# Normalising both graphs of a pair on VectorE in three of four layers

**Profiler page.** The page is one execution under the profiler, slowest core; times in us unless marked ns, Lnnn a source line. Parts: engine busy times, 40 slices in busy tenths (PEclk is TensorE's granted clock), DMA queues, the critical chain, the costliest instruction groups (busy, mean ns, idle before and its releaser), DMA issues.

```text
span 116.0 us, 1470 instructions; the slowest of 8 cores (108.3 to 116.0 us)
## 1 busy us (share of the span) xinstructions
PE 87.1 (75%) x486; PEld 71.7 (62%) x486; DVE 76.9 (66%) x223; ACT 49.0 (42%) x108; POOL 54.3 (47%) x70
## 2 busy tenths in 40 slices
PE   4913740898884798677879959799999999999200
PEld 4802430785363278274649949698999999899100
DVE  5170029206669899989854999947591099788991
ACT  4010120115427295839499941549930331513400
POOL 2000296370769999496999966730800002002221
PEclk9995555559999999999999999999999999999975
DMA  3587799998100000000000000000000000100103
GB/s 86 137 141 153 133 251 324 336 355 294 37 3 6 0 0 0 0 6 0 0 0 0 6 0 0 0 0 0 6 0 0 0 0 3 45 6 0 45 0 90
DMA packets 6382, 7.14 MB, mean 62 GB/s; under 512 B 483, under 2 KB 5731, under 8 KB 6246
## 3 DMA queue, kind: packets, MB, share of 16 engines
q1 hardware_dynamic: 6374, 7.04, 22.3%
HBM read 6.51 MB, written 0.52 MB: 61 GB/s over the span
## 4 chain that ended last, share of the span: by engine, by line
DVE 32%; PE 30%; DMA 11%; issue 9%; SPq 7%; POOL 6%; ACT 2%; POOLq 1%; DVEq 0%
DMA adj<-in_adj 11%; PE bank L1203 9%; PE bank L1246 8%; DVE shift L733 3%; DVE bn L720 3%; SPq L249 3%; POOL rstd L370 3%; PE bank L1047 3%; DVE stats L724 2%; DVE var_eps L727 2%; PE bank L1033 2%; PE bank L1151 2%; PE bank L1179 2%; DVE room L802 1%; DVE room L785 1%
## 5 line engine op out<-in xcount | busy, mean ns | idle before, releaser
L1203 PE MATMUL bank<-conv_h,w_hi 128*128 128x256 f32 x52 | 15.1, 290 | 1.4 <-DVE conv_l L818 1.4
L376 POOL TENSOR_TENSOR rstd<-var_eps,minus_half 128x2 f32<-128x2 f32 (+1 forms) x5 | 3.2, 640 | 26.1 <-DVE var_eps L928 26.1
L1203 PE MATMUL bank<-conv_l,w_hi 128*128 128x256 f32 x52 | 14.7, 283 | 0.0
L1203 PE MATMUL bank<-conv_h,w_lo 128*128 128x256 f32 x52 | 14.7, 283 | 0.0
L1047 PE MATMUL bank<-adjt,x_in 128*128 128x256 f32 x16 | 7.6, 643 | 9.2 <-DMA x_in<-in_x 4.8
L370 POOL TENSOR_TENSOR rstd<-var_eps,minus_half 128x2 f32<-128x2 f32 x12 | 8.8, 734 | 11.5 <-DVE var_eps L727 11.3
L333 POOL TENSOR_TENSOR w_lo<-w_raw,w_hi 128x384 fp32r<-128x384 f32 (+1 forms) x13 | 12.2, 960 | 1.2 <-ACT w_hi L583 1.2
L1047 PEld LDWEIGHTS bank<-adjt,x_in 128*128 128x128 f32 x16 | 4.9, 327 | 11.1 <-DMA x_in<-in_x 5.3
L1203 PEld LDWEIGHTS bank<-conv_h,w_hi 128*128 128x128 f32 x52 | 9.8, 189 | 1.7 <-DVE conv_l L818 1.6
L1203 PEld LDWEIGHTS bank<-conv_h,w_lo 128*128 128x128 f32 x52 | 9.8, 189 | 0.0
L1203 PEld LDWEIGHTS bank<-conv_l,w_hi 128*128 128x128 f32 x52 | 9.8, 189 | 0.0
(11 more groups left out here) (147 smaller groups left out, 255.5 us busy)
## 6 DMA issues: line engine op xcount, KB each, us to landing
w_raw<-in_w_split SPq DMA_DIRECT2D x1, 1280.0 KB, 13.5
adjt<-in_adj_t SPq DMA_DIRECT2D x4, 256.0 KB, 8.3
adj<-in_adj SPq DMA_DIRECT2D x2, 512.0 KB, 12.2
adjt_kept<-in_adj_t SPq DMA_DIRECT2D x2, 512.0 KB, 12.7
w_raw<-in_w_split SPq DMA_DIRECT2D x1, 576.0 KB, 11.9
x_in<-in_x SPq DMA_DIRECT2D x2, 256.0 KB, 7.7
mask_in<-in_mask SPq DMA_DIRECT2D x2, 256.0 KB, 8.1
out_x<-room SPq DMA_DIRECT2D x3, 128.0 KB, 1.8
```

The costliest lines, as they stand in the source:

```text
L1203: op = pe.matmul(out.rearrange("p (g n) -> p g n", g=2), block_of(wp, w), part[which][:, :, k:k + half], start=(at == 0 and n == 0), stop= ...
```

**Starting point.**

| what | us |
|---|---|
| median of 3 runs (lowest to highest) | 115.79 (115.15 to 116.81) |
| span of the profiled execution, slowest core | 116.0 |
| spans of the 8 cores in it | 108.3 to 116.0 |
| busy PE / PEld / DVE / ACT / POOL | 87.1 / 71.7 / 76.9 / 49.0 / 54.3 |

**Computes.**

```python
def _layernorm(x, axis=-1, eps=1e-05):
    m = jnp.mean(x, axis=axis, keepdims=True)
    v = jnp.var(x, axis=axis, keepdims=True)
    return (x - m) / jnp.sqrt(v + eps)

# x: (32, 256, 128), adj: (32, 256, 256)
x = _layernorm(x + _L0_gnn_ref(x, adj, ...))            # prelu(adj @ (x W) + bias)
x = _layernorm(x + _L1_gnn_ref(x, adj, ...))            # relu(((1+eps) x + adj x) W1 + b1) W2 + b2
x = _layernorm(x + _L2_gnn_ref(x, nodemask, adj, ...))  # softmax((x W x^T) * adj, masked) x
x = _layernorm(x + _L3_gnn_ref(x, adj, ...))            # conv, exp(-distance) messages, GRU gates
```

**Patch.** DVE normalises g1 as well as g0, with the same subtract and multiply; the shift, its tile and ScalarE's scalings are gone. Each graph's pair of blocks waits for its own root. In layer 0 of pair b both statistics now come before both normalisations; elsewhere the g1 normalisation stands where the shift stood, or directly behind that of g0.

```diff
 # ScalarE
-            def scaled(n, p, dst, z, name):
-                act.wait_ge(sem(f"shift{n}"), p.n)
-                for i in range(tiles, blocks):
-                    act.activation(dst[:, i, :], block_of(z, i), ACT.Identity, bias=p.shift[:, n, i:i + 1],
-                                   scale=p.rstd[:, n, i:i + 1]).then_inc(sem(name), 1)
...
 # ScalarE's list (norm0, norm1 and norm2 of a and b go in the same way)
             positive_part(b)
-            norm0(a)
             copy_u1(a, 0)
...
             copy_q(b, 1)
-            norm2(a)
             high_weights(8)
             high_x3(a)
...
 # VectorE
-            def shift(n, p):
-                dve.wait_ge(sem(f"rstd{n}"), 2 * p.n)
-                dve.scalar_tensor_tensor(out=p.shift[:, n, tiles:blocks], in0=p.stats[:, n, tiles:blocks, 0], scalar=-1.0,
-                                         in1=p.rstd[:, n, tiles:blocks], op0=ALU.mult, op1=ALU.mult)\
-                    .then_inc(sem(f"shift{n}"), 1)
-
-            def normalize(n, p, dst, z, name):
-                dve.wait_ge(sem(f"rstd{n}"), 2 * p.k + 1)
-                for i in range(tiles):
+            def normalize(n, p, g, dst, z, name):
+                dve.wait_ge(sem(f"rstd{n}"), 2 * p.k + g + 1)
+                for i in range(tiles * g, tiles * (g + 1)):
                     dve.tensor_scalar(dst[:, i, :], block_of(z, i), p.stats[:, n, i, 0:1], p.rstd[:, n, i:i + 1],
-                                      ALU.subtract, ALU.mult).then_inc(sem(name), 1)
+                                      ALU.subtract, ALU.mult).then_inc(sem(f"{name}_g{g}"), 1)
...
 # VectorE's list
             statistics0(a, 1)
-            norm0(a)
-            shift0(a)
+            norm0(a, 0)
+            norm0(a, 1)
             residual0(b)
             statistics0(b, 0)
-            norm0(b)
             statistics0(b, 1)
-            shift0(b)
+            norm0(b, 0)
+            norm0(b, 1)
             residual1(a)
             statistics1(a, 0)
             statistics1(a, 1)
-            norm1(a)
-            shift1(a)
+            norm1(a, 0)
+            norm1(a, 1)
             bias_in_parts(GATE_BIAS, SUMMED_ROWS, False)
             weigh_scores(a, 0)
             weigh_scores(a, 1)
             residual1(b)
             statistics1(b, 0)
             statistics1(b, 1)
-            norm1(b)
+            norm1(b, 0)
+            norm1(b, 1)
             invert_sums(a)
-            shift1(b)
             residual2(a)
             statistics2(a, 0)
             statistics2(a, 1)
-            norm2(a)
-            shift2(a)
+            norm2(a, 0)
+            norm2(a, 1)
             weigh_scores(b, 0)
...
             statistics2(b, 1)
-            norm2(b)
+            norm2(b, 0)
+            norm2(b, 1)
             base_xc(a)
-            shift2(b)
             low_features(a)
```

More of the change, by code:

```diff
@@ L156, in __init__ @@
                 self.rstd = own("rstd", [P, 4, blocks])
-                self.shift = own("shift", [P, 4, blocks])
                 self.u0, self.relu0, self.z0 = slot(0), slot(1), slot(2)
@@ L757, in statistics0, with norm0 @@
                 statistics(0, p, g, p.z0)
[L759 to L763, removed]
+            def norm0(p, g):
+                normalize(0, p, g, p.x1, p.z0, "x1")
             def residual1(p):
@@ L771, in statistics1, with norm1 @@
                 statistics(1, p, g, p.z1)
[L773 to L777, removed]
+            def norm1(p, g):
+                normalize(1, p, g, p.x2, p.z1, "x2")
             def weigh_scores(p, g):
@@ L808, in statistics2, with norm2 @@
                 statistics(2, p, g, p.z2)
[L810 to L814, removed]
+            def norm2(p, g):
+                normalize(2, p, g, p.x3, p.z2, "x3")
             def low(name, part, src, high, p, ready):
```

**Effect.** The edit cost 5.0% of the run time.

| | kernel before | changed kernel |
|---|---|---|
| median, us (lowest to highest) | 116.22 (115.15 to 116.81), 4 runs | 121.43 (120.73 to 122.49), 4 runs |
| ratio to before, 95% interval | 1 | 1.0499 (1.0438 to 1.056) |
| span of the profiled execution, us | 116.0 | 120.1 |

The account below looks back on a forecast made before the run. It took a chain changing engines as the bound: mostly DVE through three layers, TensorE from about 75 us. Costs 1.75 less 1.0 and 0.37 gave +0.4 on 115.8, so 116.2 us, range 114.4 to 118.0.

Parts of the forecast that it names:

- the price of the new work: Second-graph normalisations on VectorE where shifts stood: each pair costs the shift's time plus 0.35 us, five places 1.75 us.
- The first half: At each second-graph pair on VectorE, the first new normalisation inherits the wait the shift had; the wait is not removed.
- The second half: At each second-graph pair, the second normalisation comes behind the first at about 0.34 us, the port shared only once.
- What VectorE does next is on the chain: Bias parts, residual2, scores of b and low features start 0.35 us later, mostly on the chain; five places cost 1.75 us.
- The term for the earlier second root: Layer 0 of pair b: statistics move ahead of the first normalisation, so b's second root comes about 1.0 us earlier.
- The 0.37 us: Layer 1 of pair a: it no longer waits 0.37 us for ScalarE, counted as a gain.
- The way to the other side: Consumers, not VectorE's queue, set the chain: 0.6 us in each of three layers plus earlier root, 113.2 us; over 2% faster 0.13.
- A longer VectorE list as such: Follow-up rival: VectorE's longer list costs the time; with GpSimd held, within 1.5 us of 121.4 us; no chance given.
- TensorE's lowered clock: Follow-up rival: the clock costs the time; conv1 matmuls of pair a back to 0.23 us give 1 to 1.5 us; no chance given.

**Why the prediction was wrong.**

The forecast was 116.2 us, 0.4 us above the 115.8 us that the kernel before had on record then; the kernel took 121.43 us, above the range's 118.0 us, beside 116.22 us for the kernel before.

- **Main cause.** In this kernel a VectorE tensor_scalar from SBUF to SBUF waits while a GpSimd operation runs, and it waits once per operation, not once per stage. The five exposed second-graph pairs took 2.50, 2.61, 2.61, 1.27 and 2.48 us, 11.5 us together, where undisturbed ones take 0.60 us. With GpSimd kept idle until each pair was done, nothing else changed, the kernel took 116.13 us, ratio to before 0.9996; with GpSimd untouched and the same normalisations in a form that doesn't wait (404 ns instead of 345 ns, values of the second graph changed), it took 114.05 us. Both remove the loss from different sides, so it is shown that these waits made the kernel 5% slower.
- **The step that failed** is the price of the new work. VectorE normalises a pair of blocks where a two-element operation, the shift, had stood, and the prediction put it at "the shift's time plus 0.35 us, where the port is shared only once", so 1.75 us for five. The first half held: the first new block inherited the shift's wait. The second half held once in five: the pair of layer 2 of a took 1.27 us where its shift had taken 0.94, because only a two-element operation stood next in GpSimd's list. At the other four GpSimd had a second long operation ready, and the second block waited for that too: +1.29, +1.40, +1.40 and +1.78 us over the shifts of 1.21, 1.21, 1.21 and 0.70 us (in the last case a memset of 0.54 us too). The five excesses add up to 6.2 us, against the 1.75 us put down for them.
- **The hint was in the kernel before.** A pair of blocks took 1.42 us beside GpSimd's diagonal, which is two operations, 1.41 us together. Its two blocks took 0.74 and 0.76 us: two waits, not one wait and a free block of 0.34 us. Read as one number it hid the count.
- **What was right, in part.** What VectorE does next is on the chain, as was forecast, and up to a's residual2 each excess came through in full. From a's residual1 to b's the chain grew by 1.88 us: 1.40 for the pair and 0.48 for the rest, where the splitting of the bias into parts grew from 5.8 to 6.9 us and smaller operations around it got shorter. Up to a's residual2 it grew by 1.62 us: 1.40 for the pair and 0.20 for a reciprocal that used to fill the wait for the root and now stands behind the pair.
- **The last part of the chain** grew by 2.0 us, and there the excesses of 0.33 and 1.78 us are not what did it one for one, though they add up to nearly the same. Of the 0.33 us 0.10 came through. Then VectorE waited longer for pair a's convolution, 4.81 us from its low parts to the output against 3.71 us, with TensorE's granted clock at a mean of 0.67 there against 1.00; up to b's normalisation that made 0.9 us. The last pair's excess made 0.9 us, as the low features behind it now took 0.68 us where they had taken 1.46 us.
- **The term for the earlier second root**, 1.0 us, was right: with only that swap put into the kernel before, its stretch fell from 7.60 to 6.6 us and the kernel to 114.78 us, ratio 0.9894 (0.9805 to 0.9983). In the changed kernel the longer pair in layer 0 ate it up (7.60 - 1.0 + 1.29 = 7.9; measured 7.81).
- **The 0.37 us** for TensorE no longer waiting for ScalarE in layer 1 of a was put on a wait that did not end last. In the kernel before, TensorE had finished what residual1 adds at 33.47 us, and VectorE came to it at 34.74 us; in the changed one the two are 31.41 and 33.52 us.
- **The sum again with the measured term:** 6.2 - 1.0 = 5.2 us, and the medians differ by 121.43 - 116.22 = 5.2 us. The ratio of 1.0499 says 5.8 us (5.1 to 6.5), and the stretches 5.7 us. That the sum comes so near is luck in part: it leaves out the 0.48 and 0.20 us behind the pairs and the slower convolution, and counts in full two excesses that came through in part.
- **The way to the other side** that was named was 113.2 us, if the blocks' consumers set the chain and gained 0.6 us in each of three layers (with the earlier root, 115.8 - 1.8 - 1.0 is 113.0). Where nothing waits, the same change gives 114.05 us, which is near, but not for that reason. Its gain is in the first stage, 7.60 to 6.09 us; the three later ones take 12.77, 4.32 and 23.30 us against 12.79, 4.58 and 23.28. The earlier root alone, put into the kernel before, gives 114.78 us, and the two ratios' intervals overlap (0.9691 to 0.9915 and 0.9805 to 0.9983), so no gain from moving the scalings themselves is shown even undisturbed.

The Trainium skill, SBUF - State Buffer, Who interferes with whom, says that VectorE and GpSimd share a port pair which whichever engine issues first holds for its whole instruction, and that tensor_scalar can take it except in the form that writes out an accumulator. The traces agree on both: 2.50 us for a pair in the plain form and 0.73 us in the accumulating one beside the same pair of GpSimd operations, which took 2.48 and 2.50 us.

One rival fell and one is left with a small share. A longer VectorE list as such fell: the list was the same in the run with GpSimd held, and the loss was gone. TensorE's lowered clock cost nothing that shows up to a's residual2, where cores with mean clocks of 0.99 and 0.88, and of 0.75 and 1.00, took the same 14.67 and 6.20 us. At a's convolution a lowered clock (a mean of 0.67 in place of 1.00) goes with about 1 us of the 5.7. With GpSimd held that wait was back at 3.71 us on seven of eight cores, and two casts behind it took 1.39 and 1.36 us instead of 0.29 us each, so part of what came back there was lost to other collisions; what a full clock alone would have given the changed kernel stays open. Open too is where each part of the gain from holding GpSimd was given back: 42.6 us remain in the stretch up to the distances against 40.7 us before the change, of which these casts and a 0.17 us variance operation that took 1.15 us are single places.

**What to carry to other kernels.**

Before moving work to VectorE, lay GpSimd's list beside the place where it will run, and count operations: each fast SBUF-to-SBUF operation can wait for a whole GpSimd operation, so two short ones cost two long waits, 2.5 us for 0.6 us of work here. A slow tiny operation (0.9 us mean for two elements) is a sign of waiting, and the work put in its place inherits the wait once per instruction. Shifting one engine to avoid a collision moves it elsewhere: judge by the time, not by the operation that got short.

**What the runs showed of the hardware.**

- The wait catches tiny operations too: a two-element scalar_tensor_tensor took 1.21 us beside a 1.26 us GpSimd operation and 0.16 us without one; a two-element tensor_scalar 1.15 us against 0.17 us.
- Between back-to-back GpSimd operations the engines took turns: VectorE got exactly one operation done at the end of each GpSimd operation (the first block 0.09 us behind the first sum of taps, the second 0.09 us behind the second), and waited for all of it otherwise (four of five pairs, 2.48 to 2.61 us; the last of them for a memset of 0.54 us as well). GpSimd's own operations were no longer for it: the two sums of taps took 1.26 us each with VectorE's blocks beside them and 1.26 and 1.27 us in the run with GpSimd held.
- The accumulating form of tensor_scalar appears as TENSOR_SCALAR_CACHE_REDUCE, 401 to 406 ns for 128x128 f32 beside any GpSimd work, with an accumulator read of 0.08 us that overlaps the next one; the plain form took 339 to 1,530 ns in the changed kernel. It isn't a drop-in: with subtract and multiply the kernel's output was off by a relative error of 0.33.
- Where TensorE's granted clock had a mean of 0.65 to 0.70, the time from VectorE's `x3l` to the convolution's output was 4.22 to 5.01 us, against 3.71 us at 1.00.
